# First attention of a fused two-layer transformer block: value products over all four heads of a group, parts of the negated maxima on GpSimd

## The chip, the cores and the metric

The kernel runs as one program on the 8 cores of one Trainium2 chip, two cores for each of the four sequences of the batch. Each core has TensorE (PE; its weight loads are PEld), VectorE (DVE), ScalarE (ACT), GpSimd (POOL) and SyncE (SP), which work on their own instruction streams and meet through semaphores. The metric is the device time in microseconds of the slowest core.

## The reference

The whole program embeds image patches and text (together a sequence of T = 709 tokens, width 256) and applies attention, a feed-forward layer, a second attention and a second feed-forward layer. The change touches only the first attention:

```
qkv = x @ Wqkv                                   # x: layer norm of the tokens
q = qkv[..., :512].reshape(B, 32, S, 16)         # 32 query heads of width 16
k = qkv[..., 512:640].reshape(B, 8, S, 16)       # 8 key heads, each for 4 query heads
v = qkv[..., 640:].reshape(B, 8, S, 16)
scores = einsum('bhqd,bhkd->bhqk', q, k) / sqrt(16), causal
aw = softmax(scores)                             # 32 heads
aw = aw[:, :, 0] - lam * aw[:, :, 1]             # pairs of heads
attn = einsum('bhqk,bhkd->bhqd', aw, v) * (1 - LAMBDA_INIT)
```

## The kernel before

The stage is `stage_heads`. It handles 8 groups of 4 query heads (`NG`, `QH`); a group shares one key head and one value head. Head n = 4g + r is head r of group g. For a head, the kernel does the following.

- The queries and keys are split into bfloat16 parts, stacked in `stack`. GpSimd makes the split of a whole group (`split`: four operations on 480 columns, then eight copies into place). TensorE turns the stack of one head (`turn_q`) and of the group's key (`turn_k`) into `psM`; ScalarE copies the turned queries out (L1099) and VectorE the turned key (`k_out`, L1199).
- The scores with queries on the partitions are made in five units (`A_TILES`, `a_tile`, L1285) in three banks of `psA`. VectorE reduces them to the negated row maximum (`maxima`, L1170 and L1175) in `negm`.
- The negated maxima are cut into a bfloat16 high part (L1186) and the rest (L1189), both in `mS` (`negate`). TensorE turns them to rows 96 and 97 (`turn_m`, L1267); ScalarE copies those two rows into `qT` (L1103).
- The scores with keys on the partitions, now with the maximum subtracted by those two rows, are made in five tiles (`B_TILES`, `scores_b`, L1296) in two banks of `psB`. ScalarE takes the exponential of each tile into `e` (L1123). GpSimd zeroes what lies past the diagonal (`cut`, L1069), six operations for a whole group.
- The value products (`pv`, L1315) are cut into ten pieces (`PIECES`): a piece is one block of 128 keys against up to 512 queries, and is made for the four heads of the group at once, each on 32 rows of `psO`. Queries below 512 lie in one bank (four pieces, of 512, 384, 256 and 128 columns), the last 197 in another (five pieces of 197 and one of 69 columns). Column 16 of `v` is one, so the sums of the exponentials come with the product.
- VectorE copies a finished bank out (`o_copy`, L1195), TensorE turns it back (`turn_o`, L1273; four blocks for the first bank, two for the second), VectorE divides by the sums and multiplies by the coefficient (`o_out`, L1206 to L1212), and GpSimd adds the two heads of a pair (`add_pairs`, L1055).

**The order is written out by hand.** TensorE's loop is `period(g)` with four slots r = 0 to 3. In slot r of period g it makes the A units two heads ahead (head 4g + r + 2), the B tiles of head 4g + r, turns the queries three heads ahead (at step u = 2), the negated maxima one head ahead (at u = 3, `M_STEP`), and makes pieces of the products of group g - 1. `PIECES_AT` says which pieces a slot gets and `PV_STEP` at which step u the first of them comes, one per step. Slot 0 ends with the turning of the next group's key, slots 1 and 2 with the turns of the outputs of group g - 2, each behind ScalarE's copies out of `psM`.

VectorE runs the maxima two heads ahead; after unit 0 and unit 1 of a head it makes the two parts of the maxima of the head before (L1186, L1189), and in slot 0 it copies the two banks of outputs after units 2 and 4. GpSimd's period has the cuts of group g - 1, the copy of the values of group g (L1085), the split of group g + 2 and the two `add_pairs` of group g - 2. ScalarE's period has the exponentials, with the copy of turned queries behind the second and the copy of turned maxima behind the third.

Of the kernel before, what the change touches and what calls it, by code (L numbers as in the profile page):

```python
# [9 lines left out]
ALU = mybir.AluOpType  # L10
# [3 lines left out]
P = 128  # L14
# [10 lines left out]
NT = -(-T // P)  # L25
# [151 lines left out]
class RawHeads:  # L177
# [33 lines left out]
    def split(self, eng, g, step):  # L211
# [9 lines left out]
        eng.tensor_tensor(part(both, 0), x, zeros(5), ALU.add).then_inc(step, 1)  # L221
        eng.wait_ge(step, n + 1)
        eng.tensor_tensor(t1, x, part(both, 0), ALU.subtract).then_inc(step, 1)
        eng.wait_ge(step, n + 2)
        eng.tensor_tensor(part(both, 3), t1, zeros(5), ALU.add).then_inc(step, 1)
        eng.wait_ge(step, n + 3)
        eng.tensor_tensor(t2, t1, part(both, 3), ALU.subtract).then_inc(step, 1)
# [535 lines left out]
GROUPS = 8  # L763
# [3 lines left out]
QH = 4  # L767
# [222 lines left out]
def stage_heads(k, front):  # L990
# [6 lines left out]
    with ExitStack() as ctx:  # L997
# [24 lines left out]
        turned = lambda g, half: {(NG - 2, 1): psA[:, 0, :], (NG - 1, 0): psA[:, 1, :], (NG - 1, 1): psA[:, 2, :]}.get((g, half), psM)  # L1022
# [10 lines left out]
        with nc.Block() as block:  # L1033
# [10 lines left out]
            def _(pool):  # L1044
# [13 lines left out]
                front.split(pool, 1, front.s_step)  # L1058
                pool.wait_ge(s_init, 2)

                def period(g):
                    s = g % 2
                    if 1 <= g <= NG:

                        def cut(r0, r1, signal):
                            for piece in DIAGONAL:
                                _, _, cols, at = PIECES[piece]
# [7 lines left out]
                        else:  # L1075
# [4 lines left out]
                            cut(QH - 1, QH, s_sel)  # L1080
                    if g < NG:
# [52 lines left out]
            def _(dve):  # L1134
# [1357 lines left out]
```

## Time and profile before

| | |
|---|---|
| median of 3 runs | 491.03 us (486.95 to 499.24) |
| the profiled execution's own time | 490.21 us |
| its span, slowest core (core 2) | 488.5 us |
| spans of the eight cores | 482.3 to 488.5 us |
| busy over the span: PE, DVE, ACT, POOL | 82%, 71%, 62%, 37% |
| the loop of the first attention | 86.5 to 241.4 us of the span |
| end of its stage | about 249 us |

The profile shows the slowest core. Times in rows are microseconds from the span's start. "Busy" of PE is the sum of modelled matmul durations with their drain, so a busy PE is not PE at its peak. What stands in brackets behind a row is the time the engine sat idle before it and what released it.

### The profile page before, as it was taken

To read this page: it belongs to the slowest core of one execution; us is meant where nothing else is said; L and a number is where in the kernel's file an instruction comes from. 1 tells how busy PE (TensorE), PEld (TensorE's weight loads), DVE (VectorE), ACT (ScalarE), POOL (GpSimd) and SP (SyncE) were. 2 spreads that over 40 slices of the span, in tenths; PEclk is the share of its full clock that TensorE was granted. 3 is DMA by queue.
4 is the path that set the end of the run, shared out by engine and by line. 5 is a ranking of instruction groups with operands and counts; after the bars stand their busy time and mean duration, and the time that the engine had idled before them with its cause. 6 is when DMAs were issued, how large, how long until landed. Compare 5 with 4: busy or idle time off the path is not lost. (4 is left out here: it accounts for less than half of the span.)

```text
span 488.5 us, 9370 instructions; the slowest of 8 cores (482.3 to 488.5 us)
## 1 busy us (share of the span) xinstructions
PE 398.4 (82%) x3244; PEld 254.2 (52%) x3247; DVE 345.6 (71%) x1154; ACT 302.6 (62%) x588; POOL 182.6 (37%) x323
## 2 busy tenths in 40 slices
PE   0897976889899898898976567578999999998235
PEld 0485653545454454554444324377777777765014
DVE  3778885898898988978433785667666666663793
ACT  1376761998887887877601666636565665564474
POOL 7100067644837548303451035143454543311100
PEclk9955995799999999999987777989999999999655
DMA  8990356668910000000003000010000000000000
GB/s 185 311 219 4 77 115 99 66 72 177 211 12 1 3 3 2 0 1 3 1 1 119 1 1 0 1 54 1 3 1 0 2 2 1 0 2 1 1 1 32
DMA packets 65969, 21.84 MB, mean 45 GB/s; under 512 B 53939, under 2 KB 63562, under 8 KB 65922
## 3 DMA queue, kind: packets, MB, share of 16 engines
q1 hardware_dynamic: 64650, 19.77, 19.5%
q10 hardware_dynamic: 1272, 1.48, 1.3%
q8 instruction: 26, 0.43, 0.4%
q14 instruction: 21, 0.17, 0.1%
HBM read 17.76 MB, written 3.48 MB: 43 GB/s over the span
## 5 line engine op out<-in xcount | busy, mean ns | idle before, releaser
L1123 ACT ACTIVATE heads_e<-heads_psB 128x512 f32<-128x512 f32 (+3 forms) x160 | 85.8, 560 | 24.6 <-PE heads_psB L1296 22.9
L2173 ACT ACTIVATE attn_e<-attn_masked_scores,attn_negm 128x709 f32<-128x709 f32 (+5 forms) x96 | 58.6, 613 | 44.6 <-DVE attn_negm L2216 44.4
L2216 DVE CUSTOM_DVE_ANT_0 attn_masked_scores<-attn_psS,raw_stack 128x709 f32<-128x709 f32 (+5 forms) x96 | 49.4, 560 | 20.1 <-PE attn_psS L2314 10.1
L1296 PE MATMUL heads_psB<-heads_qT,heads_kT 98*128 98x197 bf16 (+2 forms) x320 | 56.9, 268 | 8.0 <-ACT heads_e L1123 7.9
L1175 DVE CUSTOM_DVE_ANT_0 heads_masked<-heads_psA,raw_mask 128x454 bf16<-128x454 f32 (+3 forms) x128 | 50.7, 423 | 13.9 <-PE heads_psA L1285 13.7
L1285 PE MATMUL heads_psA<-heads_kT,heads_qT 96*128 96x454 bf16 (+6 forms) x256 | 56.6, 305 | 1.5 <-ACT heads_qT L1099 1.0
L1315 PE MATMUL heads_psO<-heads_e,heads_v 128*32 128x197 f32 (+5 forms) x640 | 49.9, 370 | 0.4 <-POOL heads_e L1069 0.4
L1170 DVE TENSOR_REDUCE heads_mpart<-heads_psA 128x1 f32<-128x512 f32 x64 | 41.4, 651 | 3.2 <-PE heads_psA L1285 3.1
L1069 POOL TENSOR_SCALAR_AFFINE_SELECT heads_e<-heads_e 128x512 f32<-128x512 f32 (+5 forms) x54 | 28.2, 562 | 37.3 <-ACT heads_e L1123 37.3
L1296 PEld LDWEIGHTS heads_psB<-heads_qT,heads_kT 98*128 98x128 bf16 x320 | 26.7, 99 | 26.9 <-ACT heads_qT L1103 10.5
L1285 PEld LDWEIGHTS heads_psA<-heads_kT,heads_qT 96*128 96x128 bf16 (+1 forms) x256 | 20.0, 103 | 29.7 <-DVE heads_mpart L1170 14.1
L1099 ACT ACTIVATE heads_qT<-heads_psM 96x768 bf16<-96x768 bf16 x32 | 25.6, 801 | 9.5 <-PE heads_psM L1260 9.5
L1949 POOL TENSOR_TENSOR attn_q_rest<-raw_raw,attn_q_upper 128x710 fp32r<-128x710 f32 x7 | 11.8, 1692 | 37.8 <-DVE attn_q_upper L1944 37.8
L1103 ACT ACTIVATE heads_qT<-heads_psM 2x710 bf16<-2x710 bf16 x32 | 24.2, 756 | 2.8 <-PE heads_psM L1267 1.9
L1175 DVE CUSTOM_DVE_ANT_0 heads_masked<-heads_psA,raw_mask,heads_mpart 128x128 bf16<-128x128 f32 x64 | 24.3, 380 | 0.0
L1315 PEld LDWEIGHTS heads_psO<-heads_e,heads_v 128*32 128x32 f32 x640 | 16.9, 108 | 12.0 <-issue 9.3
L2314 PE MATMUL attn_psS<-raw_raw 64*128 64x454 f32 (+3 forms) x128 | 20.5, 414 | 1.9 <-DVE attn_negm L2216 1.9
L1055 POOL TENSOR_TENSOR all_att<-heads_w 128x128 f32<-128x128 f32 (+1 forms) x16 | 6.2, 389 | 41.6 <-DVE heads_w L1212 41.6
L2378 PE MATMUL attn_psO<-attn_e,raw_rest 128*64 128x355 f32 (+5 forms) x168 | 18.9, 344 | 0.0
L2173 ACT ACTIVATION_READ_ACCUMULATOR attn_e<-attn_masked_scores,attn_negm 128x1 f32 (+1 forms) x96 | 18.1, 188 | 0.0
L1260 PE MATMUL heads_psM<-all_ident,raw_stack 128*96 128x128 bf16 x192 | 17.3, 230 | 0.9 <-DVE heads_kT L1199 0.9
L1766 ACT ACTIVATE ffn_sg<-ffn_psG,ffn_tk 128x512 f32<-128x512 f32 x18 | 11.9, 683 | 8.7 <-PE ffn_psU L1880 7.9
(400 smaller groups left out, 992.4 us busy)
## 6 DMA issues: line engine op xcount, KB each, us to landing
front_w<-in_L_ffn_w SPq DMA_DIRECT2D x2, 1024.0 KB, 16.4
q_scratch<-qkv_o SPq DMA_DIRECT2D x6, 256.0 KB, 2.1
raw_raw<-q_scratch SPq DMA_DIRECT2D x32, 48.0 KB, 3.2
front_w<-in_L_ffn_w_gate SPq DMA_DIRECT2D x1, 1024.0 KB, 12.0
front_w<-in_L_ffn_w_up SPq DMA_DIRECT2D x1, 1024.0 KB, 15.9
front_w<-in_L_ffn_w_down SPq DMA_DIRECT2D x1, 1024.0 KB, 16.2
all_wc<-in_L_attn_Wc SPq DMA_DIRECT2D x1, 1024.0 KB, 13.8
all_wq<-in_L_attn_Wq SPq DMA_DIRECT2D x2, 512.0 KB, 16.0
```

The lines of the kernel that those rows point to most:

```text
L1069: pool.affine_select(out=block, in_=block, compare_op=ALU.is_ge, fill=0.0, base=0, pattern=[[0, r1 - r0], [1, min(P, cols)]], channel_mult ...
L1099: act.activation(qT[0:96, r, :], psQ[0:96, 0:TP], ACT.Copy).then_inc(s_qT, 1)
L1103: act.activation(qT[96:98, r, 0:T + 1], psMb[96:98, 0:T + 1], ACT.Copy).then_inc(s_mT, 1)
L1123: act.activation(e[:, s, r, B_AT[u]:B_AT[u] + B_COLS[u]], psB[:, (r + u) % 2, 0:B_COLS[u]], ACT.Exp, scale=HD ** -0.5).then_inc(s_exp, 1)
L1170: last = dve.tensor_reduce(far, scores, AX.X, ALU.max, negate=True)
L1175: last = dve.tensor_tensor_reduce(masked[0:rows, M_AT[i]:M_AT[i] + cols], scores, mask[0:rows, end - cols:end], -1.0, far if k0 else 3e38, ...
L1285: last = pe.matmul(psA[0:rows, bank, at:at + cols], qT[0:96, r, Q_AT[i]:Q_AT[i] + rows], kT[0:96, s, k0:k0 + cols], start=True, stop=True)
L1296: last = pe.matmul(psB[:, (r + u) % 2, at:at + cols], kT[:, s, j * P:(j + 1) * P], qT[:, r, q0:q0 + cols], start=True, stop=True)
L1315: last = pe.matmul(psO[32 * r:32 * r + 32, bank, c0:c0 + cols], v[:, s, j, :], e[:, s, r, at:at + cols], start=(j == 0), stop=final)
L2173: act.activation(e[0:rows, s, hh, E_AT[j]:E_AT[j] + w], masked[0:rows, u % 4, 0:w], ACT.Exp, bias=negm[0:rows, s, u:u + 1], scale=-1.0, ac ...
L2216: dve.tensor_tensor_reduce(masked[0:rows, u % 4, 0:w], psS[0:rows, b0:b0 + w], mask[0:rows, K_AT[j]:K_AT[j] + w], -1.0, 3e38, ALU.add, ALU ...
L2314: last = pe.matmul(psS[0:rows, at[hh]:at[hh] + 2 * Q_OWN[j]], kk[dims[hh], s, keys], q[dims[hh], s, :].rearrange("p (two n) -> p two n", t ...
```

## The change

Five things are changed in the stage.

1. `negate`, the two operations that make the parts of the negated maxima, moves from VectorE to GpSimd, with the same waits (all units of the head reduced; the maxima of two heads ago turned). GpSimd's period now holds, in this order: negate(4g+1), the cuts, negate(4g+2), the first four operations of the split, negate(4g+3), the other eight, negate(4g+4), the copy of the values, `add_pairs`. VectorE waits for the parts of head n - 2 before the maxima of head n overwrite `negm`.
2. `split` can be made in two halves.
3. The order of the pieces is turned round: those of the last 197 queries (`x[1] >= 512`) come first, except in the last group, which keeps the order of before (`pieces_of`, `diagonal_of`). `halves_of` gives the order of the two banks.
4. `PIECES_AT` goes from [0, 0, 4, 7, 10] to [0, 3, 6, 7, 10] and `PV_STEP` from 1 to (3, 1, 2, 1): slot 0 gets three 197-wide pieces at steps 3 to 5, slot 1 two 197-wide and the 69-wide one at 1 to 3, slot 2 the 512-wide piece at step 2, slot 3 those of 384, 256 and 128 at 1 to 3.
5. The copies, turns and divisions of the outputs follow that order: the bank of the last queries is copied out in slot 3 of the same period, the other in slot 0 of the next one; the turn at the end of slot 1 has two blocks and that of slot 2 four. A first piece of a bank waits for that bank's own copy and not for both.

```
-PIECES = sorted(..., key=lambda x: (x[1] >= 512, x[0]))
-PIECES_AT = [0, 0, 4, 7, 10]
-PV_STEP = 1
+PIECES = sorted(..., key=lambda x: (x[1] < 512, x[0]))
+FAR_PIECES = sum(x[1] >= 512 for x in PIECES)
+def pieces_of(g):
+    return PIECES if g < GROUPS - 1 else PIECES[FAR_PIECES:] + PIECES[:FAR_PIECES]
+def diagonal_of(g):
+    return [n for n, (j, q, _, _) in enumerate(pieces_of(g)) if q == j * P]
+def halves_of(g):
+    return (1, 0) if g < GROUPS - 1 else (0, 1)
+PIECES_AT = [0, 3, 6, 7, 10]
+PV_STEP = (3, 1, 2, 1)
...
 # GpSimd
+                def negate(n):
+                    s = n % 2
+                    if n >= 4 * NG:
+                        return
+                    pool.wait_ge(s_max, AU * n + AU)
+                    if n >= 2:
+                        pool.wait_ge(s_M, n - 1)
+                    pool.tensor_copy(mS[:, s, :, 0], negm[:, s, :]).then_inc(s_mh, 1)
+                    pool.wait_ge(s_mh, n + 1)
+                    pool.tensor_tensor(mS[:, s, :, 1], negm[:, s, :], mS[:, s, :, 0], ALU.subtract).then_inc(s_mS, 1)
-                front.split(pool, 1, front.s_step)
+                front.split(pool, 1, front.s_step, 0)
                 pool.wait_ge(s_init, 2)
+                negate(0)
+                front.split(pool, 1, front.s_step, 1)
                 def period(g):
+                    negate(4 * g + 1)
...
                             cut(QH - 1, QH, s_sel)
+                    negate(4 * g + 2)
+                    if g + 2 < NG:
+                        pool.wait_ge(s_Q, 4 * g + 4)
+                        front.split(pool, g + 2, front.s_step, 0)
+                    negate(4 * g + 3)
+                    if g + 2 < NG:
+                        front.split(pool, g + 2, front.s_step, 1)
+                    negate(4 * g + 4)
                     if g < NG:
...
-                    if g + 2 < NG:
-                        pool.wait_ge(s_Q, 4 * g + 4)
-                        front.split(pool, g + 2, front.s_step)
 # VectorE
+                    if n >= 2:
+                        dve.wait_ge(s_mS, n - 1)
...
-                            if n + 1 < 4 * NG:
-                                negate(n + 1, (r + 1) % 2, u)
-                            if r == 0 and u in (2, 4) and (g >= 2):
-                                o_copy(g - 2, u // 2 - 1)
+                            if u == 2 and r == 0 and g >= 2:
+                                o_copy(g - 2, 1)
+                            if u == 2 and r == 3 and 1 <= g < NG:
+                                o_copy(g - 1, 0)
 # TensorE
                     if piece == 0:
                         pe.wait_ge(s_vc, g + 1)
                         pe.wait_ge(s_exp, 20 * g + 20)
-                        if g >= 1:
-                            pe.wait_ge(s_oT, 2 * g)
+                    if j == 0 and g >= 1:
+                        pe.wait_ge(s_oT, 2 * (g - 1) + 1 + halves_of(g - 1).index(q0 // 512))
...
-                            if has_pv and 0 <= u - PV_STEP < PIECES_AT[r + 1] - PIECES_AT[r]:
-                                pv(g - 1, 1 - s, PIECES_AT[r] + u - PV_STEP)
+                            if has_pv and 0 <= u - PV_STEP[r] < PIECES_AT[r + 1] - PIECES_AT[r]:
+                                pv(g - 1, 1 - s, PIECES_AT[r] + u - PV_STEP[r])
```

## Rows read from the trace of the kernel before

**Rows 1.** Windows: one head, groups 1, 3, 6, 7; busy PE, PEld, DVE, ACT, POOL.

```profile
100.14:104.28 4.14, 3.19 (x30) 1.94 (x31) 4.07 (x19) 4.01 (x9) 0.00 (x0) 1.00 0.49 49
104.28:123.81 19.53, 18.06 (x206) 9.63 (x207) 15.88 (x69) 16.45 (x29) 10.88 (x19) 1.00 0.80 150
...
143.87:163.93 20.06, 18.75 (x212) 10.23 (x213) 17.89 (x74) 16.45 (x29) 11.64 (x21) 1.00 0.01 2
...
204.06:224.12 20.06, 18.75 (x212) 10.23 (x213) 16.75 (x74) 16.45 (x29) 4.51 (x9) 1.00 0.01 2
224.12:241.40 17.28, 15.73 (x170) 7.65 (x170) 10.53 (x45) 13.89 (x25) 7.10 (x15) 1.00 0.00 1
```

**Rows 2.** Windows: slots 0 to 3 of group 3, same columns.

```profile
143.90:148.22 4.32, 3.53 (x36) 2.29 (x37) 4.08 (x19) 4.04 (x8) 4.01 (x8) 1.00 0.01 2
148.22:154.40 6.18, 6.18 (x68) 2.99 (x66) 5.25 (x18) 4.37 (x8) 5.87 (x8) 1.00 0.01 3
154.40:159.19 4.79, 4.74 (x57) 2.56 (x56) 4.28 (x20) 3.92 (x7) 1.44 (x6) 1.00 0.00 0
159.19:163.96 4.77, 4.29 (x55) 2.38 (x55) 4.29 (x19) 4.12 (x8) 0.32 (x1) 1.00 0.02 5
```

**Rows 3.** Windows of heads_psO alone, slots 1 and 3: PE, PEld, DVE.

```profile
148.22:154.40 6.18, 3.16 (x32) 0.79 (x32) 0.00 (x0) 1.00 0.01 3
...
159.19:163.96 4.77, 1.58 (x24) 0.63 (x24) 0.00 (x0) 1.00 0.02 5
```

**Rows 4.** Timeline, slots 1 and 3: start, duration, engine; value pieces and exponentials.

```profile
148.53 1.07 PE L1315 MATMUL heads_psO<-heads_e,heads_v 128*32 128x512 f32 x8
...
150.15 0.60 ACT L1123 ACTIVATE heads_e<-heads_psB 128x512 f32<-128x512 f32 x1 [0.92 <-PE heads_psB L1296]
150.38 0.85 PE L1315 MATMUL heads_psO<-heads_e,heads_v 128*32 128x384 f32 x8
...
159.50 0.54 PE L1315 MATMUL heads_psO<-heads_e,heads_v 128*32 128x197 f32 x8
...
160.60 0.60 ACT L1123 ACTIVATE heads_e<-heads_psB 128x512 f32<-128x512 f32 x1 [0.39 <-PE heads_psB L1296]
```

**Rows 5.** Timeline: the cast of the maxima in slot 1 of groups 3, 6.

```profile
148.97 1.09 POOL L223 TENSOR_TENSOR raw_rest<-raw_raw,raw_stack 128x480 f32<-128x480 f32 x1
149.08 1.02 DVE L1186 CAST heads_mS<-heads_negm 128x6 bf16<-128x6 f32 x1
...
209.27 0.17 DVE L1186 CAST heads_mS<-heads_negm 128x6 bf16<-128x6 f32 x1
```

**Rows 6.** Timeline: what lies around the negated maxima in slot 0, group 3.

```profile
143.46 0.68 DVE L1170 TENSOR_REDUCE heads_mpart<-heads_psA 128x1 f32<-128x512 f32 x1
...
144.21 3.42 POOL L1069 TENSOR_SCALAR_AFFINE_SELECT heads_e<-heads_e 128x512 f32<-128x512 f32 x6 [4.16 <-ACT heads_e L1123]
...
145.35 0.47 PE L1267 MATMUL heads_psM<-all_ident,heads_mS 70*2 70x70 bf16 x6
...
155.16 0.26 POOL L237 CAST raw_stack<-raw_rest 128x96 bf16<-128x96 f32 x1
```

**Rows 7.** Timeline: TensorE at the ends of slots 0, 1 and 2, group 3.

```profile
145.96 0.37 PE L1296 MATMUL heads_psB<-heads_qT,heads_kT 98*128 98x197 bf16 x3
...
146.64 0.34 PE L1296 MATMUL heads_psB<-heads_qT,heads_kT 98*128 98x197 bf16 x2 [0.31 <-ACT heads_e L1123]
...
147.46 0.51 PE L1255 MATMUL heads_psM<-all_ident,raw_stack 128*98 128x128 bf16 x6 [0.48 <-issue]
...
153.55 0.60 PE L1273 MATMUL heads_psM<-all_identf,heads_oT 128*128 128x128 f32 x4
...
153.99 0.57 PE L1285 MATMUL heads_psA<-heads_kT,heads_qT 96*128 96x512 bf16 x2
...
158.54 0.41 PE L1273 MATMUL heads_psM<-all_identf,heads_oT 128*128 128x128 f32 x2
...
158.78 0.57 PE L1285 MATMUL heads_psA<-heads_kT,heads_qT 96*128 96x512 bf16 x2
```

More of the change, by code:

```diff
@@ L209, in constants, with split @@
         pool.wait_ge(self.s_init, 2)
-    def split(self, eng, g, step):
+    def split(self, eng, g, step, half=None):
         s, n = g % 2, 4 * g
@@ L219, in split @@
         q, kk, both = slice(0, 4), slice(4, 5), slice(0, 5)
[L221 to L227, printed above, removed]
+        if half != 1:
+            eng.tensor_tensor(part(both, 0), x, zeros(5), ALU.add).then_inc(step, 1)
+            eng.wait_ge(step, n + 1)
+            eng.tensor_tensor(t1, x, part(both, 0), ALU.subtract).then_inc(step, 1)
+            eng.wait_ge(step, n + 2)
+            eng.tensor_tensor(part(both, 3), t1, zeros(5), ALU.add).then_inc(step, 1)
+            eng.wait_ge(step, n + 3)
+            eng.tensor_tensor(t2, t1, part(both, 3), ALU.subtract).then_inc(step, 1)
+        if half == 0:
+            return
         eng.wait_ge(step, n + 4)
@@ L1050, in add_pairs @@
                 def add_pairs(g, s):
-                    for half, (c0, c1) in enumerate(((0, 4), (4, 6))):
-                        pool.wait_ge(s_on, 2 * g + half + 1)
+                    for n, half in enumerate(halves_of(g)):
+                        c0, c1 = ((0, 4), (4, 6))[half]
+                        pool.wait_ge(s_on, 2 * g + n + 1)
                         x = w[:, s, c0:c1, :, :].rearrange("p c (n two) d -> p c n two d", two=2)
@@ L1245, in _ @@
                     period(g)
-                for half in range(2):
-                    o_copy(NG - 1, half)
-                    o_out(NG - 1, (NG - 1) % 2, half)
+                for n in range(2):
+                    o_copy(NG - 1, n)
+                    o_out(NG - 1, (NG - 1) % 2, n)
             @block.tensor
@@ L1268, in turn_m, with turn_o @@
                     last.then_inc(s_M, 1)
-                def turn_o(g, half):
-                    c0, c1 = ((0, 4), (4, 6))[half]
+                def turn_o(g, n):
+                    c0, c1 = ((0, 4), (4, 6))[halves_of(g)[n]]
                     for c in range(c0, c1):
-                        last = pe.transpose(turned(g, half)[:, (c - c0) * P:(c - c0 + 1) * P], oT[:, c * P:(c + 1) * P], k.identf[:, :])
+                        last = pe.transpose(turned(g, n)[:, (c - c0) * P:(c - c0 + 1) * P], oT[:, c * P:(c + 1) * P], k.identf[:, :])
                     last.then_inc(s_oturn, 1)
@@ L1300, in pv @@
                 def pv(g, s, piece):
-                    j, q0, cols, at = PIECES[piece]
+                    pieces, diagonal = pieces_of(g), diagonal_of(g)
+                    j, q0, cols, at = pieces[piece]
                     if piece == 0:
@@ L1378, in _ @@
                 pe.wait_ge(s_on, 2 * (NG - 3) + 2)
-                for half in range(2):
-                    pe.wait_ge(s_oT, 2 * (NG - 2) + half + 1)
-                    turn_o(NG - 2, half)
+                for n in range(2):
+                    pe.wait_ge(s_oT, 2 * (NG - 2) + n + 1)
+                    turn_o(NG - 2, n)
                 for piece in range(len(PIECES)):
```

46 lines of the change are left out of this document (19 added, 27 removed).

## The prediction

> **What bounds the kernel now.** I read the group-sized windows first. The first attention runs 32 heads in 8 groups of 4. A head without value products beside it takes 4.14 us; the groups behind it take 19.53, then 20.06, and the last one 17.28 up to its last exponential [rows 1]. In a 20.06 us group TensorE is busy 18.75, VectorE 17.89, ScalarE 16.45 and GpSimd 11.64. No engine is full over the group, so the bound must be read head by head.
>
> The windows of one group's four heads (I call them slots 0 to 3) show where it sits [rows 2]. Slot 1 takes 6.18 us and TensorE is busy in all of them; slots 2 and 3 take 4.79 and 4.77, slot 0 only 4.32. The products of the previous group explain the order: 3.16 us of TensorE in slot 1 (four wide pieces), 1.58 in slot 3 [rows 3], none in slot 0, where TensorE is busy only 3.53 of 4.32 us [rows 2].
>
> What ends last in slots 1 to 3 is ScalarE's wait for the second tile of scores. The first piece is issued just ahead of that tile, and ScalarE then waits 0.92 us behind a 512-wide piece and 0.39 us behind a 197-wide one [rows 4].
>
> VectorE is not the bound, and the trace holds its own test of that. In group 3 the cast of the negated maxima took 1.02 us while a GpSimd TENSOR_TENSOR ran; in group 6, where GpSimd has no more split to make, the same cast took 0.17 us [rows 5]. VectorE's busy time fell from 17.89 to 16.75 us between these groups, and the group still took 20.06 us [rows 1].
>
> **Part 1: the two operations on negated maxima go to GpSimd.** VectorE loses 32 casts and 32 subtractions. The group comparison above took 1.14 us of VectorE's time away and moved nothing. So I cost this part at 0. The other end: had VectorE's time counted in full, the 1.14 us of delay would come back in each of groups 1 to 5, 5.7 us. I take 0 because group 6 is the same code at full pace.
>
> Where cover could fail is GpSimd's own order. An operation on 96 columns takes it 0.26 us [rows 6]. The new ones have 6 columns; a copy and a dependent subtraction cost at most about 0.6 us and at least nothing beyond what VectorE needs now. In slot 0 the maxima of the coming head are ready when VectorE starts the next head's reduction at 143.46, and TensorE turns the parts at 145.35, so 1.9 us are there for 0.6 us of work. The six cuts of the diagonal follow at 144.21 and last 3.42 us [rows 6]: they may start 0.1 us later, and their first user, the fifth piece, now stands in slot 1. The negation after the cuts starts at 147.6, when VectorE finishes that head anyway; its turn is in slot 1, which begins at 148.22 [rows 2], with three microseconds to spare. The split for the group after next is cut in two by a negation and ends later by the wait between its halves, but TensorE needs it only at the end of slot 0 of the next group. The value copy moves behind it, and is used in the next group as well. VectorE's new wait, ahead of a head's first reduction, is for parts asked for two heads earlier: it holds nothing.
>
> By the Trainium skill (GPSIMD Engine Reference, § 1 Specifications), GpSimd shares its SBUF interfaces with VectorE and collides with VectorE instructions that run in a two-port mode or have two SBUF inputs. The 1.02 us cast agrees with that. By the rule those collisions end here, and VectorE gets its 1.14 us per group back; the sum goes by group 6 and counts none of it.
>
> **Part 2: the pieces.** From zero, four, three and three they become three, three, one and three. I walk the slots of group 3.
>
> Slot 0 gets three 197-wide pieces at steps 3 to 5, behind both first score tiles, so ScalarE's pair of first exponentials stays unbroken. TensorE now has two holes there: two tiles of scores take 0.41 us of issue (158.78 to the slot's end at 159.19), 0.2 each, but from the three matmuls at 145.96 to the next two it takes 0.68, and from 146.64 to turning K 0.82 [rows 7]. That is 0.48 plus 0.66, or 1.14 us of holes. Three pieces of about 0.5 us (each is 0.54 with its drain [rows 4]) are 1.47. So 0.33 us sticks out, and the slot becomes 4.65. Bounds: nothing sticks out, or all 1.47 does.
>
> Slot 1 now has what slot 3 has now plus the short turn of the outputs (two blocks), which slot 2 carries now at nearly the same total. So 4.79 instead of 6.18. The gain is 1.39.
>
> Slot 2 gets one 512-wide piece at step 2. The second tile comes at once (0.39 us saved), but the third comes a wide piece later. Walked from the slot's first tile at 0, with the distances of slots 2 and 3 now: first exponential 0.41, second 0.9, the 96-row copy 1.4 to 2.1, the piece from 1.1 to 2.05, third tile ready at 2.6, the copy of the turned maxima 3.2 to 3.98, then the turn of outputs. That turn must wait for this copy, as it does now, and has four blocks instead of two: 0.44 us until the next issue (153.55 to 153.99) instead of 0.24 (158.54 to 158.78) [rows 7]. The next head's two tiles take 0.41, and the slot ends at 4.93. Now it is 4.79, so it loses 0.14. Bounds: 4.14, the head without pieces, and 5.3, the same plus a whole wide piece.
>
> Slot 3 gets the 384, 256 and 128-wide pieces in the place of 197, 197 and 69. The one ahead of the second tile is 0.85 instead of 0.54 us [rows 4], 0.31 more; a step behind, the third tile is 0.3 later again against ScalarE's copy, of which part is absorbed. As a cross-check I take slot 1 now, at 6.18, and shift its chain by a size at each of its first two pieces (0.21 and again 0.21 at the third tile) and drop its last piece and its turn of outputs: that gives 5.0. Now 4.77, so it loses 0.25. Bounds: 4.77 and 5.5.
>
> Sum for a middle group: 4.65 + 4.79 + 4.93 + 5.02 = 19.39 against 20.06, a gain of 0.67 us. **The gain of 1.39 us in slot 1 is half given back** in the other three. Groups 2 to 6 give 3.3 us. Group 1 has no turns of outputs; its slot 1 is shorter now too, and it gives 0.5. Group 7 (17.28 us) gains the same 1.39 in slot 1, has no K to turn behind the pieces of slot 0, and in its last slots has no heads ahead to turn and score, so that the wide pieces there have less beside them to stretch. I give it 1.4 less 0.4, 1.0. The tail behind the loop now has the 512-wide copy and the four-block turn last: 0.2 us lost, from the differences just used. Total 3.3 + 0.5 + 1.0 − 0.2 = 4.6, near 5 with the collisions of group 0 gone. Nothing else runs across the end of this stage, so it reaches the end whole.
>
> **From the profile to the median.** The profiled execution took 490.21 us, 1.7 us more than its slowest core's span of 488.5; the median of the runs shown is 491.03. 490.2 − 4.7 is 485.5 us. What this measurement can tell from no change is about 2%, 10 us.
>
> **Rivals.** *A, the pieces fit wholly.* If all starving goes, the group is as long as TensorE's busy time, 18.75 us: 1.31 times five, and about 2.7 for groups 1 and 7, gives 9.2 us and 481. For it: slot 0 has holes, and VectorE is freed of its lag. Against it: in slots 1 to 3 a piece still stands ahead of the second or third tile. The page above sides with this rival: if VectorE's 1.14 us count after all, because it becomes late once slot 1 is shorter, its return is part of these 9 us. As TensorE's busy time holds drains, the floor may lie lower, at ScalarE's 16.45; then 475 is possible.
>
> *B, nothing moves.* The products cost ScalarE's waiting wherever they stand: three in slot 0 cost 0.47 more than I say, the wide ones in slots 2 and 3 another 0.2. Then 490. For it: no piece is removed. Against it: slot 1 alone is wholly TensorE's, and it loses 1.8 us of products.
>
> *C, slower.* It is the pieces in slot 0. They stand ahead of turning K, and turning K stands ahead of the next head's tiles; if TensorE's holes don't take them, because the third exponential frees the bank later, all 1.47 us lands on that chain. Slot 0 is then 5.8, the turn of four blocks makes slot 2 5.2 and slot 3 reaches 5.3: 21.1, a loss of 1.0 us per group and 497 us. It decides from the point where slot 0 takes more than 1.0 us above its 4.32. Against it are the two holes read above. A GpSimd that answers late would join here: only from 1.9 us in slot 0 would it hold the turn of the maxima, three times my upper price.
>
> **Chances.** Forecast 0.62, A 0.20, B 0.12, C 0.06. Beyond 2% faster, below 481.2, lies over half of A and the fast edge of the forecast: 0.19. Slower by over 2% would need C worse than priced: 0.03. The rest, 0.78, is within 2%. The range takes most of A, B whole and leaves C: 478.5 to 491.5.
>
> **What would show it.** In the profile after: slot 0 longer (near 4.65), slot 1 near 4.8, slots 2 and 3 not shorter; the middle groups all near 19.4. ScalarE's wait of 0.92 us gone from slot 1, a wait of about 0.6 ahead of the third exponential in slot 2, one of about 0.7 ahead of the second in slot 3. GpSimd's copy and subtraction at 0.15 to 0.3 us each, and no wait of TensorE for them. The time around the stage unchanged. I would be wrong if slot 0 took its pieces at no cost, if VectorE's relief shortened slots 2 and 3, or if TensorE waited for GpSimd.

## The result and the profile after

| | before | after |
|---|---|---|
| median of 23 runs each | 497.29 us (486.95 to 502.78) | 495.81 us (485.29 to 522.63) |
| ratio after / before | | 0.993 [0.991, 0.995] |
| profiled execution, span of its slowest core | 490.21 us, 488.5 | 486.21 us, 484.5 |
| loop of heads (first tile of head 0 to that of head 31) | 151.3 us | 147.9 us |

A middle group is one of groups 2 to 6. The change makes the kernel 0.7% faster, which is some 3.4 us of 490. That is under the 2% from which the measurement calls a kernel faster, but the interval of the ratio leaves out 1. One thing has to be known about the medians: most of the 23 executions of each kernel were disturbed (15 of after's, at 493 us and more), the undisturbed ones of after lie at 485.3 to 487.6 us, and the ratio is made from undisturbed ones alone.

The windows of after show where the loop's 3.4 us are. The columns are those of [rows 1, 2]: group 1 and group 3, then slots 0 to 3 of group 3. A slot runs from a head's first tile of scores for the exponentials to that of the next head.

```profile
105.05:124.40 19.35, 17.90 (x206) 9.64 (x207) 14.34 (x63) 16.22 (x29) 12.12 (x26) 1.00 0.75 167
...
144.04:163.68 19.64, 18.62 (x213) 10.26 (x214) 16.23 (x66) 16.23 (x29) 13.05 (x29) 1.00 0.01 2
...
144.04:148.74 4.70, 4.70 (x61) 2.74 (x61) 3.70 (x16) 4.16 (x8) 4.50 (x10) 1.00 0.02 5
148.74:153.54 4.80, 4.54 (x58) 2.57 (x57) 3.87 (x16) 3.93 (x7) 3.81 (x6) 1.00 0.00 0
153.54:158.50 4.96, 4.58 (x43) 2.60 (x43) 3.99 (x17) 4.24 (x8) 3.70 (x12) 1.00 0.00 0
158.50:163.68 5.18, 4.80 (x56) 2.35 (x55) 4.67 (x19) 3.90 (x7) 1.04 (x4) 1.00 0.02 3
```

Compare them with [rows 1, 2]. A middle group went from 20.06 to 19.64 us. Slot 1 lost 1.38 us (6.18 to 4.80), and slots 0, 2 and 3 took back 0.38, 0.17 and 0.41. VectorE's busy time in group 3 fell from 17.89 to 16.23 us with eight instructions fewer, and GpSimd's rose from 11.64 to 13.05. Group 1 gained 0.18 us, group 0 0.25 (17.76 to 17.51), the last group's first three slots 0.89 (13.73 to 12.84), and the tail behind the loop gave 0.51 back (11.25 to 11.76, up to the last `add_pairs`). From its first tile of scores to its end the stage is 2.9 us shorter. The two slowest cores' spans differ by 4.0 us. The other 1.1 us lie outside the stage, where cores of one and the same execution differ by more: in before what follows the stage takes 235.9 to 239.4 us.

TensorE's work on heads_psO is now spread out: 1.79, 1.58, 1.06 and 2.09 us in slots 0 to 3 of group 3, where slots 0, 1 and 3 held 0, 3.16 and 1.58 before [rows 3].

The timeline of after, group 3 of core 0 (start, duration, engine, line, operation, and in brackets the idle time ahead and who ended it), has the waits that the prediction named.

```profile
143.84 0.19 POOL L1089 CAST heads_mS<-heads_negm 128x6 bf16<-128x6 f32 x1 [3.56 <-DVE heads_negm L1220]
144.12 0.20 POOL L1091 TENSOR_TENSOR heads_mS<-heads_negm,heads_mS 128x6 bf16<-128x6 f32 x1
144.35 3.41 POOL L1107 TENSOR_SCALAR_AFFINE_SELECT heads_e<-heads_e 128x512 f32<-128x512 f32 x6
...
150.14 0.60 ACT L1166 ACTIVATE heads_e<-heads_psB 128x512 f32<-128x512 f32 x1 [0.39 <-PE heads_psB L1331]
...
154.60 1.06 PE L1352 MATMUL heads_psO<-heads_e,heads_v 128*32 128x512 f32 x8
...
156.20 0.55 ACT L1166 ACTIVATE heads_e<-heads_psB 128x453 f32<-128x453 f32 x1 [0.47 <-PE heads_psB L1331]
...
158.81 0.85 PE L1352 MATMUL heads_psO<-heads_e,heads_v 128*32 128x384 f32 x8
...
160.22 0.60 ACT L1166 ACTIVATE heads_e<-heads_psB 128x512 f32<-128x512 f32 x1 [0.70 <-PE heads_psB L1331]
```

In slot 1 ScalarE's wait for the second tile is 0.39 us where it was 0.92 [rows 4]. In slot 2 it now waits 0.47 us ahead of the third exponential, behind the 512-wide piece, and in slot 3 0.70 us ahead of the second, behind the 384-wide one. GpSimd makes the parts of the negated maxima in 0.19 and 0.20 us, and the first cut of the diagonal starts 0.31 us into the slot, exactly where it did before (144.21 in a slot that began at 143.90 [rows 2, 6]). What the trace of after can't tell is which of the two parts of the change the 0.42 us of a middle group belong to. That took the experiments.

### The profile page after: what moved, and what is told of

Read it like the earlier page. It is cut to its first block and busy times, and to the rows that moved or that the text cites. A ratio compares the mean times of both kernels' runs of the same rounds, so it can differ in the third digit from the quotient of the medians.

```text
span 484.5 us, 9406 instructions; the slowest of 8 cores (472.3 to 484.5 us)
## 1 busy us (share of the span) xinstructions
PE 391.8 (81%) x3244; PEld 251.6 (52%) x3247; DVE 335.0 (69%) x1090; ACT 300.4 (62%) x588; POOL 193.5 (40%) x387
## 3 DMA queue, kind: packets, MB, share of 16 engines
HBM read 17.76 MB, written 3.48 MB: 44 GB/s over the span
## 5 line engine op out<-in xcount | busy, mean ns | idle before, releaser
L1166 ACT ACTIVATE heads_e<-heads_psB 128x512 f32<-128x512 f32 (+3 forms) x160 | 84.2, 559 | 23.4 <-PE heads_psB L1331 21.7
L1331 PE MATMUL heads_psB<-heads_qT,heads_kT 98*128 98x197 bf16 (+2 forms) x320 | 55.6, 266 | 6.4 <-ACT heads_e L1166 6.4
L1215 DVE TENSOR_REDUCE heads_mpart<-heads_psA 128x1 f32<-128x512 f32 x64 | 39.2, 652 | 4.2 <-PE heads_psA L1320 4.1
L1320 PEld LDWEIGHTS heads_psA<-heads_kT,heads_qT 96*128 96x128 bf16 (+1 forms) x256 | 19.8, 103 | 25.2 <-issue 11.8
L1089 POOL CAST heads_mS<-heads_negm 128x6 bf16<-128x6 f32 x32 | 6.2, 193 | 53.5 <-DVE heads_negm L1220 53.5
L2210 ACT ACTIVATION_READ_ACCUMULATOR attn_e<-attn_masked_scores,attn_negm 128x1 f32 (+1 forms) x96 | 17.9, 186 | 0.0
L1926 PE MATMUL ffn_psH<-all_ident,ffn_hq 128*128 128x128 bf16 x56 | 5.5, 256 | 14.0 <-POOL ffn_hq L1892 6.9
```

The lines of the kernel that those rows point to most:

```text
L1166: act.activation(e[:, s, r, B_AT[u]:B_AT[u] + B_COLS[u]], psB[:, (r + u) % 2, 0:B_COLS[u]], ACT.Exp, scale=HD ** -0.5).then_inc(s_exp, 1)
L1215: last = dve.tensor_reduce(far, scores, AX.X, ALU.max, negate=True)
L1320: last = pe.matmul(psA[0:rows, bank, at:at + cols], qT[0:96, r, Q_AT[i]:Q_AT[i] + rows], kT[0:96, s, k0:k0 + cols], start=True, stop=True)
L1331: last = pe.matmul(psB[:, (r + u) % 2, at:at + cols], kT[:, s, j * P:(j + 1) * P], qT[:, r, q0:q0 + cols], start=True, stop=True)
L2210: act.activation(e[0:rows, s, hh, E_AT[j]:E_AT[j] + w], masked[0:rows, u % 4, 0:w], ACT.Exp, bias=negm[0:rows, s, u:u + 1], scale=-1.0, ac ...
```

## The experiments

Two theories stood at the start. **Mine:** the gain is the pieces' alone; they cost ScalarE's wait wherever they stand ahead of a tile it needs, and the negation's move is worth nothing. **The rival:** VectorE's time counts once slot 1 is shorter, so that part of the gain belongs to the move. The first kernels each make one part alone.

**The negation alone.** The kernel before, with only the two operations moved to GpSimd and the split in its two halves.

```
- dve.tensor_copy(mS[:, s, :, 0], negm[:, s, :]).then_inc(s_mh, 1)
+ pool.tensor_copy(mS[:, s, :, 0], negm[:, s, :]).then_inc(s_mh, 1)
...
- dve.tensor_tensor(mS[:, s, :, 1], negm[:, s, :], mS[:, s, :, 0], ALU.subtract).then_inc(s_mS, 1)
+ pool.tensor_tensor(mS[:, s, :, 1], negm[:, s, :], mS[:, s, :, 0], ALU.subtract).then_inc(s_mS, 1)
```

> The kernel of before with only the negated maxima moved to GpSimd, the pieces where they were. Theory: middle groups stay at 20.06 us (slots 4.32, 6.18, 4.79, 4.77) because TensorE fills slot 1; time equal to before within 0.3%. Rival (VectorE's relief counts): slots 2 and 3 fall by 0.3 to 0.5 us each, groups near 19.2, 1% faster.

Measured: ratio 1.006 [1.000, 1.013]. The windows of group 3 and of its slot 1, in this kernel:

```profile
144.11:164.25 20.14, 18.83 (x212) 10.23 (x213) 16.52 (x66) 16.45 (x29) 13.06 (x30) 1.00 0.01 2
...
148.43:154.61 6.18, 6.18 (x67) 2.99 (x66) 3.97 (x16) 4.38 (x8) 4.44 (x7) 1.00 0.01 3
```

VectorE's busy time fell by 1.37 us against group 3 of before, and the group took 20.14 us instead of 20.06. Slot 1 is the same 6.18 with TensorE busy in all of it. So with the pieces where they were, the move is worth nothing in groups 1 to 6 (only group 0 is shorter, by 0.2 us on most cores), as group 6 of before had said [rows 1]. The product heads_rc at the start of slot 2 took 0.65 us in groups 2 to 5 of this kernel, against 0.17 in group 3 of before on the same core, and the slot grew by only 0.08.

**The pieces alone.** After, with the two operations back on VectorE between its reductions.

```
- negate(4 * g + 1)
...
+ def negate(n, s, u):
+     if u == 0: ... dve.tensor_copy(mS[:, s, :, 0], negm[:, s, :])
+     if u == 1: ... dve.tensor_tensor(mS[:, s, :, 1], negm[:, s, :], mS[:, s, :, 0], ALU.subtract)
```

> The changed kernel with the parts of the negated maxima made on VectorE again, where they were; only the pieces stay moved. Theory (the gain is the pieces' alone): middle groups 19.64 us as in the changed kernel, at most 0.1 more, and the same time as the changed kernel. Rival (VectorE became the bound once slot 1 was shorter, and the move to GpSimd pays): VectorE gets back up to 1.1 us of delay in each of groups 1 to 5, those groups are 0.5 to 1.1 us longer than 19.64, while group 6, without a split, stays at 19.64.

The first profile of this kernel was taken while the clock granted to TensorE was 0.81 in this stage instead of 1.00, so its groups (22.47 us) say nothing beside the others. Its timed runs gave 0.996 [0.991, 1.001]. The same kernel was run again:

> The same kernel as the first run with the pieces only, for a profile at full clock. Theory (the gain is the pieces' alone): all middle groups 19.64 us, 19.75 at most. Rival (once slot 1 is shorter, VectorE's collisions with GpSimd in slots 1 and 2 hold the scores): groups 1 to 5 are 0.5 to 1.1 us longer than 19.64 and group 6, whose GpSimd has no split, is 19.64.

Measured: 0.997 [0.990, 1.005] and a clock of 1.00. Windows of groups 1, 3 and 6 and of slot 2 of group 3:

```profile
103.52:123.58 20.06, 18.04 (x207) 9.67 (x208) 16.36 (x70) 16.25 (x29) 10.88 (x19) 1.00 0.83 169
143.49:163.41 19.92, 18.82 (x213) 10.25 (x213) 17.69 (x74) 16.30 (x29) 11.63 (x21) 1.00 0.01 2
203.24:222.88 19.64, 18.62 (x213) 10.27 (x214) 16.66 (x74) 16.24 (x29) 4.52 (x9) 1.00 0.01 2
...
152.99:158.23 5.24, 4.78 (x43) 2.59 (x43) 4.63 (x19) 4.30 (x8) 2.36 (x9) 1.00 0.00 0
```

The groups decide here, as the ratios of this kernel and of after overlap. Group 6, where GpSimd makes no split, takes 19.64 us with the negation on VectorE, exactly as after. Groups 2 to 5 take 19.9, which is 0.28 more, and group 1 takes 20.06, 0.71 more than after and 0.53 more than before. The 0.28 us lie in slot 2 (5.24 against 4.96). The timeline of this kernel, and then one row of after at the same place, show what is late there:

```profile
149.83 0.61 DVE L1213 TENSOR_TENSOR heads_mS<-heads_negm,heads_mS 128x6 bf16<-128x6 f32 x1
...
152.95 0.51 POOL L236 COPY raw_stack<-raw_stack 128x384 bf16<-128x384 bf16 x1
153.02 0.46 DVE L1233 TENSOR_TENSOR heads_rc<-heads_rc,heads_coef 128x8 f32<-128x8 f32 x1
```

```profile
153.57 0.17 DVE L1243 TENSOR_TENSOR heads_rc<-heads_rc,heads_coef 128x8 f32<-128x8 f32 x1
```

It is not the negation itself. The subtraction of six columns takes VectorE 0.61 us in slot 1, and slot 1 is 4.80 us in both kernels. It is the product heads_rc at the start of slot 2: 0.46 us beside a copy of GpSimd's split, 0.17 in after, and the difference is the whole 0.28. This holds on all eight cores: 0.42 to 0.47 us in groups 2 to 5 here, 0.17 in the same groups of after, and 0.17 in group 6 of both. With the negations in GpSimd's order the split comes later, and its addition of 384 columns starts 0.07 us behind VectorE's product instead of a copy starting ahead of it. In groups 2 to 5, then, the move pays by where it puts GpSimd's split, which the prediction did not count.

In group 1 it is VectorE's time. Its slot 1 is 0.70 us longer than in after (5.47 against 4.77):

```profile
108.49 0.91 DVE L1175 TENSOR_TENSOR heads_lt<-heads_lt 128x1 f32<-128x1 f32 x1
...
111.70 0.31 PE L1294 MATMUL heads_psM<-all_ident,heads_mS 70*2 70x70 bf16 x3 [0.49 <-DVE heads_mS L1213]
```

A one-column operation for the coefficient, which is made once, in this slot, stood 0.91 us beside a GpSimd subtraction (0.15 in after), and TensorE then waits 0.49 us for VectorE's parts of the maxima.

Over the loop of heads the pieces alone give 1.3 us (151.3 to 150.0), and with the negation moved too it is 3.4. **So the larger share, 2.1 of 3.4 us, comes from the part that I costed at nothing,** although that part alone gives nothing either: 1.0 in groups 2 to 5, 0.7 in group 1 and 0.4 in group 0. Both theories had half: the pieces had to go before a delay of VectorE could show.

**Pieces later and pieces earlier.** My account says that a piece costs what ScalarE waits for it: ahead of the second tile or the third. Then it should cost less behind the third tile. The next kernel is after with one line changed, so that in every slot the pieces begin at step 3 or 4. The one behind it is the opposite, slot 0's pieces moved ahead.

```
- PV_STEP = (3, 1, 2, 1)
+ PV_STEP = (3, 3, 4, 3)
```

> The changed kernel with the pieces of slots 1, 2 and 3 at steps 3, 4 and 3 in place of 1, 2 and 1: no piece ahead of the second or third tile of scores any more. Theory (what slots 1 to 3 lose is ScalarE's wait behind a piece, and TensorE has about 1.1 us of holes behind step 3): slot 0 4.70 as now, slot 1 4.7, slot 2 4.6, slot 3 5.0, group 19.0 against 19.64, ratio to before 0.985. Rival (TensorE's work sets the slots wherever the pieces stand): group stays at 19.6, ratio 0.993.

```
- PV_STEP = (3, 1, 2, 1)
+ PV_STEP = (1, 1, 2, 1)
```

> The changed kernel with slot 0's three pieces at steps 1 to 3 in place of 3 to 5, all else as it is. Theory (a piece costs little in TensorE's holes behind step 3 and 0.4 to 0.5 us ahead of the second tile): slot 0 grows from 4.70 to 5.0 or more, the other slots stay. Rival (three pieces cost the same wherever they stand in slot 0, or less at the front since they leave the turn of K alone): slot 0 4.5 to 4.7.

Late pieces measured 0.985 [0.980, 0.990] against before. Early pieces in slot 0 measured 1.000 [0.994, 1.007]. Windows of the late kernel, group 3 of core 0 and its slots 0 to 3, then slot 2 of core 1:

```profile
137.28:156.09 18.81, 18.70 (x213) 10.47 (x212) 15.70 (x65) 15.87 (x28) 13.11 (x30) 1.00 0.01 2
...
137.28:141.99 4.71, 4.71 (x62) 2.75 (x60) 4.04 (x16) 3.92 (x7) 3.97 (x9) 1.00 0.02 5
141.99:146.42 4.43, 4.43 (x57) 2.69 (x56) 3.72 (x16) 3.92 (x7) 4.11 (x6) 1.00 0.00 0
146.42:151.04 4.62, 4.57 (x43) 2.62 (x42) 3.81 (x18) 4.00 (x7) 3.90 (x13) 1.00 0.00 0
151.04:156.09 5.05, 4.99 (x55) 2.42 (x54) 4.13 (x18) 4.03 (x7) 1.12 (x5) 1.00 0.02 3
...
148.58:153.88 5.30, 4.77 (x43) 2.61 (x42) 4.49 (x18) 4.14 (x7) 3.86 (x13) 1.00 0.00 0
```

And ScalarE in slot 1 of core 0:

```profile
142.41 1.09 ACT L1166 ACTIVATE heads_e<-heads_psB 128x512 f32<-128x512 f32 x2 [0.68 <-PE heads_psB L1331]
```

The first two exponentials now follow each other without a wait. The group takes 18.81 us, and TensorE is busy in 18.70 of them: the starving is gone, and the floor that rival A took from [rows 1] is reached. Slot 1 lost another 0.37 us, slot 2 0.34 (on core 0), slot 3 0.13; slot 0, whose pieces did not move, is unchanged. The early kernel's windows of slot 0 and of group 3 give the other side:

```profile
142.24:147.17 4.93, 4.88 (x60) 2.81 (x61) 3.97 (x16) 4.27 (x8) 3.82 (x8) 1.00 0.02 5
142.24:162.11 19.87, 18.80 (x212) 10.32 (x213) 16.51 (x66) 16.46 (x29) 13.12 (x29) 1.00 0.01 2
```

The same three pieces, two steps earlier, cost 0.23 us more (4.93 against 4.70), and nothing else in group 3 moved; group 1 is 0.64 us longer than in after and the last three slots are 0.47. I had expected 5.0 or more in slot 0, so the direction is shown and the size is smaller.

**A more even spread.** The late kernel leaves 5.05 us in slot 3, so I took one piece out of it and put the wide pieces in another order.

```
- PIECES_AT = [0, 3, 6, 7, 10]
+ PIECES_AT = [0, 3, 6, 8, 10]
...
- PV_STEP = (3, 1, 2, 1)
+ PV_STEP = (3, 3, 4, 4)
```

The order of the wide pieces became 512, 128, 384, 256.

> Like the run with late pieces, and the four pieces of the first bank reordered (512, 128, 384, 256) so that slot 2 takes 512 and 128 and slot 3 takes 384 and 256, at steps 4 and 5. Theory: slot 2 4.8, slot 3 4.5, slots 0 and 1 4.7 each, group 18.7, ratio to before 0.983. Rival: two pieces behind step 4 land on the chain to the next head's tiles in slot 2 (behind them stands the turn of outputs), which then takes 5.2 or more, and nothing is won over the late pieces.

Measured: 0.992 [0.986, 0.997]. Windows of its slots 2 and 3:

```profile
148.94:154.06 5.12, 5.07 (x51) 2.76 (x50) 3.81 (x17) 4.00 (x7) 4.06 (x13) 1.00 0.00 0
154.06:158.89 4.83, 4.76 (x47) 2.28 (x46) 4.06 (x18) 3.98 (x7) 1.01 (x4) 1.00 0.02 3
```

The second piece made slot 2 0.50 us longer than in the late kernel and slot 3 only 0.22 shorter. TensorE is busy in nearly all of both, and the group takes 19.09 us against 18.81, so the even spread loses: by then the slots are bound by TensorE's own order, and moving a piece moves its whole length.

**Why slot 2 takes 4.62 us on one core and 5.30 on another.** In the late kernel groups take 18.81 or 19.49 us, and the difference is all in slot 2. The timelines of core 0, then of core 1:

```profile
146.46 0.17 DVE L1243 TENSOR_TENSOR heads_rc<-heads_rc,heads_coef 128x8 f32<-128x8 f32 x1
146.46 0.85 POOL L234 TENSOR_TENSOR raw_stack<-raw_stack,raw_zero 128x384 bf16<-128x384 bf16 x1
```

```profile
148.62 0.82 POOL L234 TENSOR_TENSOR raw_stack<-raw_stack,raw_zero 128x384 bf16<-128x384 bf16 x1
148.62 0.84 DVE L1243 TENSOR_TENSOR heads_rc<-heads_rc,heads_coef 128x8 f32<-128x8 f32 x1
...
149.84 0.54 PE L1295 MATMUL heads_psM<-all_ident,raw_stack 128*96 128x128 bf16 x6 [0.46 <-DVE heads_w L1247]
```

The two instructions start in the same hundredth of a microsecond. Where GpSimd's starts 2 ns or more behind VectorE's, the product takes 0.17 us; where it starts between 8 ns ahead and 1 ns behind, the product takes 0.84, as long as GpSimd's 0.82 (16 cases of each in this kernel), and TensorE's next turn waits for VectorE's work behind it. In every group of every core, here and in the kernel with the even spread, the long product and the long slot go together. By the Trainium skill (GPSIMD Engine Reference, § 1 Specifications) VectorE and GpSimd share SBUF interfaces, and an instruction of VectorE with two SBUF inputs is of the kind that collides; heads_rc<-heads_rc,heads_coef has two, and the trace agrees with 0.84 us against 0.17. To test it, the second half of the split was turned round, so that four copies of 96 columns stand where the 384-column operation was.

```
- eng.tensor_tensor(part(q, 1), part(q, 0), zeros(4), ALU.add)
...
+ eng.tensor_copy(part(kk, 2), part(kk, 0))
+ ...
+ eng.tensor_tensor(part(q, 1), part(q, 0), zeros(4), ALU.add).then_inc(self.s_split, 1)
```

> The run with late pieces, and the second half of the split in another order: the four copies on 96 columns first and the addition on 384 columns (0.82 us) last. In the run with late pieces slot 2 took 4.62 us where VectorE's product of two SBUF tensors (rc by coef) lasted 0.17 us and 5.30 where it lasted 0.85, as long as GpSimd's addition that began just ahead of it. Theory (VectorE's product waits for the end of that GpSimd operation): with a short copy there the product lasts 0.5 us at most, slot 2 is 4.62 to 4.9 in all groups and cores, ratio to before 0.982. Rival (the two kinds of slot 2 have another cause, such as when the copy of the turned outputs is read): both kinds remain.

Measured: 0.984 [0.970, 0.998]. Windows of group 3 and of its slot 2, in this kernel:

```profile
140.31:159.23 18.92, 18.79 (x213) 10.46 (x212) 15.81 (x65) 15.92 (x28) 13.09 (x30) 1.00 0.01 2
149.46:154.19 4.73, 4.66 (x44) 2.60 (x43) 3.92 (x17) 4.04 (x7) 3.88 (x13) 1.00 0.00 0
```

And its timeline at the same place:

```profile
149.48 0.27 POOL L234 COPY raw_stack<-raw_stack 128x96 bf16<-128x96 bf16 x1
149.49 0.28 DVE L1243 TENSOR_TENSOR heads_rc<-heads_rc,heads_coef 128x8 f32<-128x8 f32 x1
```

The product now takes 0.28 us beside a copy of 0.27, and slot 2 of group 3 is 4.71 to 4.73 us on all cores: 0.11 above the lucky case, 0.57 below the unlucky one. The loop of heads takes 142.3 us on seven cores, where the late kernel had 141.9 to 144.7; on the eighth it takes 143.5, because slot 0 of its group 2 took 5.59 us, and why is open. The interval of the ratio is wide, so the kernel was run once more:

> The same kernel as the run with late pieces and the turned split, for a narrower interval: middle groups 18.8 to 18.9 us, ratio to before 0.981 to 0.984, under that of the changed kernel (0.9931).

The second profile has the same 18.91 us per middle group and 142.3 to 142.8 us of loop. This run has no ratio (491.24 us beside 496.09 for before), so the late kernels' gain on the whole rests on their two ratios. The stage is steadier with the split turned; that the whole kernel is faster by it than the late one isn't shown.

**The negation back on VectorE, with late pieces.** If the rival is right, VectorE's delays should cost more, the closer the slots are packed. The edit is the one of "the pieces alone", on the kernel just shown.

> The run with late pieces and the turned split, but the negated maxima made on VectorE as before. Theory (with TensorE's starving gone VectorE is close behind, and its cast and subtraction wait 1.3 us for GpSimd's split in slot 1): groups 1 to 5 are 0.4 to 1.1 us longer than with the negation on GpSimd, group 6 equal to within 0.2; 0.5 to 1% slower than the run on GpSimd. Rival (VectorE is nowhere the bound): groups equal within 0.1 us.

Measured: 1.010 [1.000, 1.021], slower than before by the middle value. Windows of groups 3 and 6 and of slot 1, on a core whose clock was 1.00:

```profile
141.89:162.61 20.72, 18.98 (x214) 10.47 (x212) 17.71 (x73) 16.01 (x28) 11.64 (x22) 1.00 0.01 2
...
204.05:223.59 19.54, 18.98 (x213) 10.47 (x212) 16.55 (x73) 15.90 (x28) 4.49 (x10) 1.00 0.01 2
...
146.77:152.57 5.80, 4.51 (x58) 2.68 (x57) 5.08 (x18) 4.03 (x7) 5.51 (x11) 1.00 0.00 0
```

The timeline of the same slot:

```profile
147.40 0.98 POOL L227 TENSOR_TENSOR raw_stack<-raw_rest,raw_zero 128x480 bf16<-128x480 f32 x1
147.63 0.78 DVE L1210 CAST heads_mS<-heads_negm 128x6 bf16<-128x6 f32 x1
...
148.86 0.71 DVE L1213 TENSOR_TENSOR heads_mS<-heads_negm,heads_mS 128x6 bf16<-128x6 f32 x1
...
149.63 0.31 PE L1294 MATMUL heads_psM<-all_ident,heads_mS 70*2 70x70 bf16 x3 [1.29 <-DVE heads_mS L1213]
```

TensorE waits 1.29 us for VectorE's subtraction, and the group takes 20.72 us instead of 18.92. The product heads_rc takes 0.17 us in this kernel, so here it is the negation itself that is late. Its move, worth nothing before the pieces moved and 0.28 us a group in after, is worth 1.8 us here. That is more than the 1.1 I had given as the most, and group 6, which I had expected to be equal within 0.2, is 0.73 us longer (19.54 against 18.81): its cast and subtraction take 0.17 and 0.16 us, so VectorE's place in the order is late there even without a collision.

**How late GpSimd may be.** GpSimd answers in time in after. The last pair puts chained copies of 32 columns ahead of each negation, four in one kernel and seven in the other, to find from where TensorE waits for it.

```
+ for i in range(4):
+     pool.wait_ge(s_late, 4 * n + i + 1)
+     pool.tensor_copy(late[:, 32:64], late[:, 0:32]).then_inc(s_late, 1)
  pool.tensor_copy(mS[:, s, :, 0], negm[:, s, :]).then_inc(s_mh, 1)
```

> The changed kernel with four more GpSimd copies of 32 columns, one after another, ahead of each copy of negated maxima: the parts come about 1.1 us later (4 times 0.19 and 0.08 between). In the changed kernel the parts are ready 1.17 us ahead of their turn in slot 0. Theory (GpSimd is off the path, with a reserve of 1.2 us in slot 0): middle groups stay at 19.64 us, 19.8 at most. Rival (GpSimd's answer is on the path already): every group longer by 1 us or more.

> As the run before with seven more copies, about 1.9 us. Theory: the reserve is used up by 0.7 us in slot 0, and the parts behind the cuts come about 0.8 us late in slot 1: groups 20.9 to 21.2 us, slots 2 and 3 unchanged, TensorE now shown waiting for GpSimd's subtraction. Rival (the waits are taken up by TensorE's holes): under 20.0.

One run of each, 488.85 and 505.61 us. Single times say little, and I read the groups, on core 7, whose clock was 1.00 in this stage. With four copies, groups 2 to 5 take 20.29 us instead of 19.64, above the 19.8 that I had given as the most, while groups 1 and 6 take 19.35 and 19.64 as in after. Group 0 is longer too (19.3 against 17.7 us on this core), which I did not take apart. The 0.65 us are in slot 2. Its window, and the timeline there:

```profile
150.37:155.99 5.62, 4.78 (x43) 2.60 (x43) 4.66 (x17) 4.36 (x8) 5.29 (x17) 1.00 0.00 0
```

```profile
150.13 1.09 POOL L229 TENSOR_TENSOR raw_rest<-raw_rest,raw_stack 128x480 f32<-128x480 f32 x1
150.40 0.84 DVE L1249 TENSOR_TENSOR heads_rc<-heads_rc,heads_coef 128x8 f32<-128x8 f32 x1
```

The parts of the maxima were there in time: in slot 2, 11.73 us after the group's start, where TensorE turned them at 12.71. What cost is the same collision, since the added copies moved GpSimd's split over VectorE's product (0.84 us where after has 0.17). With seven copies GpSimd is late as well. The window of slot 0, then the timeline there, and TensorE's row in slot 2:

```profile
149.59:154.95 5.36, 4.76 (x61) 2.74 (x61) 3.78 (x16) 4.27 (x8) 4.91 (x15) 1.00 0.02 5
```

```profile
151.44 0.20 POOL L1096 TENSOR_TENSOR heads_mS<-heads_negm,heads_mS 128x6 bf16<-128x6 f32 x1
151.70 0.31 PE L1308 MATMUL heads_psM<-all_ident,heads_mS 70*2 70x70 bf16 x3 [0.59 <-POOL heads_mS L1096]
...
163.80 0.47 PE L1308 MATMUL heads_psM<-all_ident,heads_mS 70*2 70x70 bf16 x6 [0.99 <-POOL heads_mS L1096]
```

In slot 0 TensorE now waits 0.59 us for GpSimd and the slot is 0.66 longer, near the 0.7 forecast; slot 1 did not move (4.80), where 0.8 had been forecast, and slot 2 grew by 1.32 to 6.29, where nothing had been: TensorE waits 0.99 us for GpSimd there, and the product takes 0.63. The group takes 21.63 us, above the 21.2 forecast. In after the parts are ready 0.28 us into slot 0 and turned at 1.45, so about 1.2 us stand in reserve there. For slot 1 they are ready at 4.16 and turned at 7.30, a reserve of 3.1 us; with seven copies they are ready at 7.63 and turned at 7.97, still in time, which is why slot 1 did not grow.

| kernel | group 1 | a middle group | group 6 | slots of group 3 | loop | ratio |
|---|---|---|---|---|---|---|
| before | 19.53 | 20.06 | 20.06 | 4.32 6.18 4.79 4.77 | 151.3 | |
| negation alone | 19.53 | 20.14 | 20.06 | 4.32 6.18 4.87 4.76 | 151.4 | 1.006 |
| pieces alone | 20.06 | 19.9 | 19.64 | 4.70 4.80 5.24 5.18 | 150.0 | 0.997 |
| after | 19.35 | 19.64 | 19.64 | 4.70 4.80 4.96 5.18 | 147.9 | 0.993 |
| slot 0's pieces early | 19.99 | 19.87 | 19.87 | 4.93 4.80 4.97 5.18 | 150.2 | 1.000 |
| even spread, late | 18.38 | 19.09 or 19.78 | 19.10 | 4.71 4.44 5.12 4.83 | 144.6 to 146.8 | 0.992 |
| late pieces | 18.31 | 18.81 or 19.49 | 18.81 | 4.71 4.43 4.62 5.05 | 141.9 to 144.7 | 0.985 |
| late, split turned | 18.31 | 18.92 | 18.81 | 4.71 4.44 4.73 5.05 | 142.3 to 143.5 | 0.984 |
| the same, negation on VectorE | 19.6 to 22.4 | 20.72 | 19.54 | 4.88 5.80 4.80 5.24 | 152.1 to 155.1 | 1.010 |

A range stands where the cores differ.

**The best version** is after with late pieces. As it stands its ratio is 0.985 [0.980, 0.990], below after's 0.993 [0.991, 0.995], so it beats both kernels. With the split turned as well the loop of heads takes 142.3 us on most cores, 9.0 less than before and 5.6 less than after, and the ratio is 0.984 with a wider interval.

## Why the prediction was wrong, and where it was right

The mechanism of the pieces came out, and so did the sizes of three of the four slots; the level of the time and the account of who gains did not.

- **The step from the profile to the median failed.** The prediction took the level from three runs (491.03 us), subtracted 4.7 from the profiled 490.2 and put 491.5 as the upper end. The measured median of before itself is 497.29 us, 6.3 above those three runs, and after's is 495.81. Why is told with the table of the result. A difference between the kernels of 1.5 to 3.4 us is much smaller than this shift. The range was made of what the change might do and held no term for where the same kernel's median may come to lie, though its three runs spanned 12 us. Beside the profiled executions, 486.21 us against a forecast of 485.5 is close, and so is 0.9931 × 490.2 = 486.8. Part of that is luck: the stage gave 2.9 us where 4.6 were forecast, and another 1.1 us of the 4.0 between the two spans came from outside it.
- **Part 1, "I cost this part at 0", failed too.** Alone it is worth nothing, as [rows 1] said and the negation alone showed. But the comparison with group 6 was made at the old placement, where slot 1 was full of TensorE's work (6.18 of 6.18 us). With slot 1 at 4.80 delays of VectorE reach the end of the group: 0.28 us in groups 2 to 5, all from the product heads_rc, and 0.71 in group 1. So one of the signs that I had named came up, VectorE's relief shortened slot 2. My rival A named the delay ("because it becomes late once slot 1 is shorter"); its 9.2 us were the price of all the starving, of which the move is 2.1.
- **The collisions** were to end with the move. In after VectorE's busy time is the same with a split as without (16.23 us in group 3, 16.24 in group 6), so there they did. But this came of where the split fell: in the late kernel it is 16.38 against 15.70 us on core 1. The cast of 1.02 us [rows 5] has one SBUF input, so it falls under the rule that the prediction names only if it ran in a two-port mode, which no trace here shows.
- **Slot 1's gain of 1.39 us** measured 1.38, and slot 0's loss of 0.33 measured 0.38. Slot 2's 0.14 measured 0.17.
- **Slot 3 was mis-sized.** The forecast was a loss of 0.25, the measurement is 0.41. ScalarE waits 0.70 us there where it waited 0.39. This is two thirds of the 0.25 us by which a middle group (19.64) missed its forecast (19.39).
- **The terms of the sum:** groups 2 to 6 gave 2.1 us (3.3 forecast), group 1 0.18 (0.5), group 7 0.89 (1.0), the tail −0.5 (−0.2). Group 0 gave 0.25, of which the sum had counted 0.1 (4.7 instead of 4.6). All the large terms were too high. Two figures on the way are off without weight: the second hole of slot 0 is 0.82 − 0.2 = 0.62 us, not 0.66, and 4.14 and a wide piece of 1.07 make 5.2, not 5.3.
- **GpSimd's side** was right: 0.19 and 0.20 us, with no wait of TensorE for them. Rival C (slot 0 above 5.3 us) needed the pieces at a worse place: even two steps earlier they made it 4.93. Rival B (nothing moves) is what that early placement measures on the whole, 1.000 [0.994, 1.007], though its loop is 1.1 us shorter than before's, which such an interval can't show.
- **The floor of rival A**, 18.75 us a group, was real, but the change as made does not reach it: the late pieces do, with 18.81. It left 0.83 us in every group.

What stays open: what makes group 0 differ between cores (17.5 to 17.9 us in after), and the single slot of 5.59 us with the split turned.

## What to carry to other kernels

Work that nobody waits for soon belongs behind the last tile that the consumer on the chain waits for, not between its tiles: the same ten pieces cost 0.83 us a group less when only their step changed. An engine shown to be off the path by a comparison inside the old schedule is off the path in that schedule only; when the change shortens the slot that hid it, cost its delays again in the new slot. When an operation moves to another engine, look also at what it pushes along there, and beside which instruction of a neighbour that comes to stand. And a predicted median needs a term for how far the same kernel's own median moves between few runs and many, which here (6.3 us) was nearly twice the effect.

## What the runs showed of the hardware

A product of two 128x8 tensors takes VectorE 0.17 us, but 0.84 us if a GpSimd operation of 0.82 us started just before it or with it, and the order within about ten nanoseconds decides: the loop of one and the same program then takes 141.9 us on one core and 144.7 on another. Beside a GpSimd copy of 0.27 us it took 0.28. In both cases, and in the kernel with four copies (GpSimd's 150.13 + 1.09, VectorE's 150.40 + 0.84), VectorE's operation ends within 0.02 us of GpSimd's, while GpSimd's is not visibly slowed (0.82 and 0.85). So these are not small costs spread over many instructions; a single instruction stands until its neighbour's ends. When a small VectorE operation lies on the chain, the long operations of GpSimd are better cut into short ones or put elsewhere, which took slot 2 from 5.30 to 4.73 us.
